# Graph attention kernel: phase B with threefold buffers, earlier loads of the spots, and fewer products of zeros

## The edit

The banks of the sums, the look-up one-hots (`look_t`) and the one-hots of the sums (`k_hot`) have three buffers in place of two; the looked-up factors use a ring of three half banks in place of four; the gathered rows are scaled into a tile of their own (`g_x`), so GpSimd no longer waits for the sum of the group before. TensorE's loop runs over groups, not pairs of groups. The spots of two steps (16 registers) are loaded at once, behind a sum and ahead of the steps that use them, twice a group; before it was eight registers, four times a group, right ahead of their use or of the look-up products. Two zero products between `clear` and the sums of each of three steps, and one in the fourth, are gone; the two at the end of each step stay.

```diff
-        onehot = [sb(f"onehot{h}", [PARTS, U, PARTS], BF16) for h in range(4)]
+        onehots = sb("onehots", [PARTS, 4 * U, PARTS], BF16)
+        onehot = [onehots[:, h * U:(h + 1) * U, :] for h in range(4)]
         onehot_t = ring("onehot_t", [PARTS, U, PARTS], F32)
-        look_t = [onehot_t[h][:, :, :].rearrange("p k m -> p (k m)").bitcast(BF16)[:, 0:U * PARTS]
-                  .rearrange("p (k m) -> p k m", m=PARTS) for h in range(2)]
+        look_t = [onehot_t[c % 2][:, :, :].rearrange("p k m -> p (k m)").bitcast(BF16)
+                  [:, c // 2 * U * PARTS:(c // 2 + 1) * U * PARTS]
+                  .rearrange("p (k m) -> p k m", m=PARTS) for c in range(3)]
...
-        k_hot = [sb("k_hot0", [PARTS, U, PARTS], F32), in_p3([U, PARTS], F32)]
+        spare = onehots[:, :, :].rearrange("p k m -> p (k m)").bitcast(F32)
+        k_hot = [sb("k_hot0", [PARTS, U, PARTS], F32), in_p3([U, PARTS], F32),
+                 spare[:, 0:U * PARTS].rearrange("p (k m) -> p k m", m=PARTS)]
+        g_x = spare[:, U * PARTS:U * PARTS + U * HID].rearrange("p (k d) -> p k d", d=HID)
...
-        bank_d = [[bank[4 + 2 * j + q][:, :].rearrange("p (k m) -> p k m", k=U // 2) for q in range(2)]
-                  for j in range(2)]
+        bank_d = [bank[4 + c][:, :].rearrange("p (k m) -> p k m", k=U // 2) for c in range(3)]
...
+        def nth(l, quad, i):
+
+            return l * (QUADS + (i % 3 == 2)) + (quad + (i // 3 + 1 + (i % 3 == 2)))
+
+        def summed(l, quad, i):
+            return k_o[i % 3], nth(l, quad, i)
+
+        def joined(l, quad, i):
+            return k_acc[i % 3], nth(l, quad, i)
+
+
+        def turned(l, quad, i):
+            if i % 3 == 0:
+                return k_onehot[0], l * (QUADS + 1) + (quad + (i // 3 + 1))
+            return k_onehot[1], l * (2 * QUADS + 1) + (quad * 2 + (2 * (i // 3) + i % 3))
...
-                        pool.wait_ge(g_o[j], l * B_BODIES + b)
...
+            spot = [[pe.alloc_register(f"pe_spot{h}_{k}") for k in range(2 * U)] for h in range(2)]
...
                def pick_rows(b, i):
-                    j, k = i % 2, b * 6 + i
+                    k = b * 3 + i
                     pe.wait_ge(*turned(l, b, i))
                     for q in range(2):
-                        if not isinstance(k, int):
-                            pe.wait_ge(k_sel, l * (2 * (K_STEPS + 1)) + (k - 2) * 2 + (q + 1))
-                        for i in range(U // 2):
+                        n = 2 * i + q
+                        if not isinstance(k, int) or n >= 3:
+
+                            pe.wait_ge(k_sel, l * (2 * (K_STEPS + 1)) + b * 6 + (n - 2))
+                        for e in range(U // 2):
                             for s in range(3):
-                                last = mm(bank_d[j][q][:, i, 0:NB], look_t[j][:, q * (U // 2) + i, :],
+                                last = mm(bank_d[n % 3][:, e, 0:NB], look_t[i % 3][:, q * (U // 2) + e, :],
                                           d3[:, s, :], start=(s == 0), stop=(s == 2))
                         last.then_inc(k_rows, 1)
 
@@ -561,44 +568,44 @@
                 def stay_busy(n):
 
                     for _ in range(n):
-                        clear(bank[0])
-
-                def sum_edges(to, hot, rows, at, ready, half):
+                        clear(bank[7])
+
+                def spots(h, at):
+
+                    pe.load(spot[h], spot_of[0:1, ds(at, 2 * U)])
+
+                def sum_edges(to, j, hot, rows, ready, half):
+                    at = [pe.snap(r, min_val=0, max_val=(U - 1) * HID)
+                          for r in spot[j // 2][j % 2 * U:(j % 2 + 1) * U]]
                     for k in range(U):
                         if k % (U // 2) == 0:
                             pe.wait_ge(ready, half + (k // (U // 2) + 1))
                         last = plus(to[:, ds(at[k], HID)], hot[:, k, :], rows[:, k, 0:HID])
                     return last
 
-                def spots(regs, at):
-                    pe.load(regs, spot_of[0:1, ds(at, U)])
-                    return [pe.snap(r, min_val=0, max_val=(U - 1) * HID) for r in regs]
-
                 pe.wait_ge(m_d, l + 1)
                 for j in range(2):
                     pick_rows(0, j)
-                mm(bank[2][:, :], zeros_b[:, 0:PARTS], zeros_b[:, :], start=True, stop=True,
-                   skip_group_check=True).then_inc(k_o[2], 1)
-                with pe.Fori(0, B_BODIES) as b:
-                    for i in range(6):
-                        k = b * 6 + i
-                        at = spots(blk[0], look_step(b, i) * U)
-                        pe.wait_ge(*joined(l, b, i - 2))
-                        clear(bank[1 + i % 2])
-                        stay_busy(2)
+                clear(bank[2]).then_inc(k_o[2], 1)
+                spots(0, 0)
+                with pe.Fori(0, QUADS) as b:
+                    m = l * QUADS + b
+                    for i in range(3):
+                        k = b * 3 + i
+                        pe.wait_ge(*joined(l, b, i - 3))
+                        clear(bank[i])
                         pe.wait_ge(k_w, l * (K_STEPS + 1) + k + 1)
-                        sum_edges(bank[1 + i % 2], k_hot[i % 2], k_x[i % 3], at, k_xs,
-                                  (l * K_STEPS + k) * 2).then_inc(k_o[i % 3], 1)
-                        if i % 3 == 1:
-                            m = l * QUADS + (b * 2 + i // 3)
-                            at = spots(blk[1], (b * 8 + (4 * (i // 3) + 3)) * U)
+                        sum_edges(bank[i], i, k_hot[i], k_x[i], k_xs, (l * K_STEPS + k) * 2).then_inc(k_o[i], 1)
+                        if i == 0:
+                            spots(1, (b * 4 + 2) * U)
+                        if i == 2:
+                            spots(0, (b * 4 + 4) * U)
                         pick_rows(b, i + 2)
-                        if i % 3 == 1:
+                        if i == 1:
                             pe.wait_ge(g_acc, m)
                             clear(bank[3])
-                            stay_busy(1)
                             pe.wait_ge(g_w, m + 1)
-                            sum_edges(bank[3], g_hot, got[i // 3], at, g_xs, m * 2).then_inc(g_o[i // 3], 1)
+                            sum_edges(bank[3], 3, g_hot, g_x, g_xs, m * 2).then_inc(g_o, 1)
                         stay_busy(2)
                 pe.sem_inc(pe_go, 1)
...
-                def scale_rows(rows, by, signal):
+                def scale_rows(to, rows, by, signal):
                     for k in range(U):
-                        last = a.activation(rows[:, k, 0:HID], rows[:, k, 0:HID], ACT.Copy, scale=by(k))
+                        last = a.activation(to[:, k, 0:HID], rows[:, k, 0:HID], ACT.Copy, scale=by(k))
                         if k % (U // 2) == U // 2 - 1:
...
                         act.wait_ge(g_got[j], (l * B_BODIES + b + 1) * GOT)
-                        scale_rows(got[j], lambda k: mask[:, ds((b * 8 + (4 * j + 3)) * U + k, 1)], g_xs)
+
+                        act.wait_ge(g_o, l * QUADS + (b * 2 + j))
+                        scale_rows(g_x, got[j], lambda k: mask[:, ds((b * 8 + (4 * j + 3)) * U + k, 1)], g_xs)
...
-                        dve.wait_ge(k_rows, l * (2 * (K_STEPS + 2)) + (k - 1) * 2)
-                    v.tensor_scalar(look_t[i % 2], k_cols[i % 3], part_f[:, :], None,
-                                    ALU.is_equal).then_inc(turned(l, b, i)[0], 1)
-
-                def look_up(j, k, at):
+                        dve.wait_ge(k_rows, l * (2 * (K_STEPS + 2)) + (k - 2) * 2)
+                    v.tensor_scalar(look_t[i % 3], k_cols[i % 3], part_f[:, :], None,
+                                    ALU.is_equal).then_inc(turned(l, b * 2, i)[0], 1)
...
-                                in1=bank_d[j][q][:, i % (U // 2), 0:NB], op0=ALU.is_equal, op1=ALU.mult,
-                                accum_out=k_weight[j][:, 0, i:i + 1])
+                                out=picked[:, e, :], in0=iota_b[:, 0:NB], scalar=col_hi[:, ds(at + e, 1)],
+                                in1=bank_d[(2 * i + q) % 3][:, e % (U // 2), 0:NB], op0=ALU.is_equal, op1=ALU.mult,
+                                accum_out=k_weight[i % 2][:, 0, e:e + 1])
...
-                    dve.wait_ge(*joined(l, b, i - 2))
-                    dve.wait_ge(*summed(l, b, i - 1))
-                    join(k_blk, bank[1 + (i - 1) % 2]).then_inc(k_acc[(i - 1) % 2], 1)
+                    dve.wait_ge(*joined(l, b * 2, i - 2))
+                    dve.wait_ge(*summed(l, b * 2, i - 1))
+                    join(k_blk, bank[(i - 1) % 3]).then_inc(k_acc[(i - 1) % 3], 1)
...
-                            dve.wait_ge(g_o[1 - i // 3], l * B_BODIES + (b + i // 3))
```

More of the change, by code:

```diff
@@ L164, in build @@
         block_of = sb("block_of", [1, TILES + AHEAD], mybir.dt.int16)
-        spot_of = sb("spot_of", [1, TILES], mybir.dt.int16)
+        spot_of = sb("spot_of", [1, TILES + 2 * U], mybir.dt.int16)
         words = p3.bitcast(I32)
@@ L266, in build @@
```

(49 more changed lines are left out.)

## What the kernel has to compute

```python
for l in range(N_LAYERS):
    f1 = jax.nn.relu(x[row] @ nb_W[l] + nb_b[l])
    f2 = jax.nn.relu(x[col] @ self_W[l] + self_b[l])
    h = jax.nn.relu(jnp.concatenate([f1, f2], axis=1) @ att1_W[l] + att1_b[l])
    log_alpha = (h @ att2_W[l] + att2_b[l])[:, 0]
    mask = jnp.clip(jax.nn.sigmoid(log_alpha) * (ZETA - GAMMA) + GAMMA, 0.0, 1.0)
    rowsum = jax.ops.segment_sum(mask, row, num_segments=n) + 1e-06
    d_inv_sqrt = jnp.clip(rowsum ** (-0.5), 0.0, 10.0)
    vals = mask * d_inv_sqrt[row] * d_inv_sqrt[col]
    x = jax.ops.segment_sum(vals[:, None] * x[col], row, num_segments=n)
    out = out + x
```

## Baseline

| what | value |
|---|---|
| median of three runs | 10440.83 us (10438.01 to 10448.54) |
| the profiled execution's own time | 10430.48 us |
| its span | 10428.7 us |
| TensorE busy | 6255.8 us (60%) |
| VectorE busy | 6494.3 us (62%) |
| ScalarE busy | 2944.1 us (28%) |
| GpSimd busy | 6172.4 us (59%) |
| granted TensorE clock, mean | 0.645 |

### Profiler output for the unedited kernel

How to read it: one execution, slowest core, us unless ns; L and a number is a source line. 1 busy time by engine, 2 the same in 40 slices (tenths; PEclk the granted TensorE clock), 3 DMA queues, 4 the chain that set the end, 5 groups by cost and what they waited for, 6 DMA issues and landing times.

```text
span 10428.7 us, 193732 instructions
## 1 busy us (share of the span) xinstructions
PE 6255.8 (60%) x45495; PEld 5445.8 (52%) x45814; DVE 6494.3 (62%) x24008; ACT 2944.1 (28%) x7919; POOL 6172.4 (59%) x6324
## 2 busy tenths in 40 slices
PE   3145555555487775555555568777555555547776
PEld 1135555555466665555555556665555555446665
DVE  8865555555567765555555556775555555557777
ACT  0021111111166662111111146664111111116665
POOL 0037777777644436777777744444777777764442
PEclk6565555555599995555555579997555555559998
DMA  0022222222533332222222353333222222253333
GB/s 20 0 52 72 71 71 72 71 72 71 77 94 96 94 91 68 72 71 72 70 72 71 71 89 93 94 96 74 71 72 71 72 71 71 71 78 97 95 94 82
DMA packets 921875, 778.07 MB, mean 75 GB/s; under 512 B 697300, under 2 KB 700660, under 8 KB 921460
## 3 DMA queue, kind: packets, MB, share of 16 engines
q0 software_dynamic: 199680, 368.45, 16.1%
q1 hardware_dynamic: 722164, 409.31, 14.7%
HBM read 620.19 MB, written 157.08 MB: 75 GB/s over the span
## 4 chain that ended last, share of the span: by engine, by line
PE 34%; POOL 24%; issue 22%; DVE 12%; DMA 6%; ACT 1%; ACTq 0%; DVEq 0%; POOLq 0%; SPq 0%
PE bank L453 13%; POOL k_hot L426 10%; POOL got L426 9%; PE bank L559 6%; PE bank L554 6%; PE bank L525 5%; POOL g_hot L426 4%; DMA got<-qx_table,index 4%; DVE acc L783 2%; DVE acc L784 2%; PE bank L515 1%; DMA k_hot<-qx_table,index 1%; DVE hidden L894 1%; DVE hidden L892 1%; DVE small L897 1%
## 5 line engine op out<-in xcount | busy, mean ns | idle before, releaser
L525 PE MATMUL bank<-p_all,onehot_t 128*128 x10032 | 2302.0, 424 | 1549.8 <-issue 1540.3
L525 PEld LDWEIGHTS bank<-p_all,onehot_t 128*128 128x128 f32 x10032 | 2187.2, 330 | 1600.8 <-issue 1600.8
L426 POOL DMA_INDIRECT got<-qx_table,index x2496 | 2388.3, 957 | 798.6 <-issue 760.2
L440 POOL DMA_INDIRECT got<-y_table,index x1248 | 1340.1, 1074 | 1752.7 <-PE bank L453 1191.0
L642 ACT ACTIVATE small<-small 128x8 f32<-128x8 f32 x624 | 130.1, 209 | 5174.6 <-DVE small L899 5174.6
L944 DVE SCALAR_TENSOR_TENSOR p_all<-iota_b,col_hi,bank 128x104 f32<-128x104 bf16 x3768 | 955.2, 319 | 833.9 <-PE bank L554 792.7
L453 PE MATMUL bank<-mask,onehot 128*128 128x3 bf16 x4992 | 667.5, 185 | 1343.8 <-DVE mask L910 1343.7
L426 POOL DMA_INDIRECT g_hot<-qx_table,index x1248 | 1197.4, 959 | 380.3 <-issue 377.8
L426 POOL DMA_INDIRECT k_hot<-qx_table,index x1248 | 1195.8, 958 | 380.4 <-issue 379.2
L453 PEld LDWEIGHTS bank<-mask,onehot 128*128 128x128 bf16 x4992 | 521.6, 104 | 1602.8 <-issue 1506.9
L559 PE MATMUL bank<-zeros_b 128*128 128x512 bf16 x2340 | 707.3, 394 | 403.2 <-issue 384.5
(11 more groups left out here) (158 smaller groups left out, 9642.8 us busy)
## 6 DMA issues: line engine op xcount, KB each, us to landing
p_all<-col_rows SPq DMA_DIRECT2D x474, 256.0 KB
kept_x<-got SPq DMA_DIRECT2D x312, 256.0 KB
k_x<-kept_x SPq DMA_DIRECT2D x312, 256.0 KB
got<-qx_table,index POOLq DMA_INDIRECT x2496
kept_x<-g_hot SPq DMA_DIRECT2D x156, 256.0 KB
p_all<-kept_x SPq DMA_DIRECT2D x156, 256.0 KB
g_hot<-qx_table,index POOLq DMA_INDIRECT x1248
k_hot<-qx_table,index POOLq DMA_INDIRECT x1248
```

The source lines that it names most:

```text
L426: pool.indirect_dma_start(got[j][:, k, :], None, qx_table, bass.IndirectOffsetOnAxis(ap=index[j][:, k:k + 1], axis=0)).then_inc(a_got[j], 16)
L440: pool.indirect_dma_start(got[j][:, k, 0:HID], None, y_table, bass.IndirectOffsetOnAxis(ap=index[j][:, k:k + 1], axis=0)).then_inc(g_got[j ...
L525: last = mm(bank_p[h][:, k, :], onehot_t[h][:, k, :], p_all[:, ds(ids[k], 1), :].rearrange("p o d -> p (o d)"), start=True, stop=True)
```

## Forecast, written ahead of the run

The prediction took TensorE to bound phase B, 156 groups of 19.2 us. Its terms, 1.7 - 0.3 - 0.2 - 0.2, gave 1.0 us a group gained, 156 us in all, and 10,285 us, range 9,960 to 10,560.

## On the chip

Run time went up by 1.7%.

The changed kernel takes 10,620.43 us (median of 8 runs, 10,615.29 to 10,625.72) against 10,442.46 us for the kernel before in the same series. The ratio is 1.017, with a 95% interval from 1.0159 to 1.0181: 178 us slower.

What follows compares the result with a forecast made beforehand.

Steps and rivals of the forecast that it cites:

- What sets the pace: In phase B TensorE sets the pace, busy 237 of 300 us; the rest is mostly issue time, 3.9 us a group.
- The price of a load: Phase B register loads: with half priced by the register, two gaps of about 2.1 us replace 3.9 us, losing 0.3 us.
- Copying registers ahead of the sums: In phase B, copying registers ahead of each sum loses its cover, an estimated loss of 0.2 us a group.
- The zero products: Seven of 17 zero products a group removed from TensorE's path in phase B, counted as 1.7 us a group gained.
- The clock: TensorE's clock in phase B, 0.96 before, has more short falls to the lower level, charged 0.2 us a group.
- The sum: Phase B terms together: 1.7 - 0.3 - 0.2 - 0.2 = 1.0 us a group gained, 156 us in all.
- The side: Whole kernel: faster, at a chance of 0.62, with 0.07 for no change and 0.31 for slower.
- The way that the prediction named to the other side: In phase B, register-priced loads leave 2.8 us or more bare, clock falls; 1.5 us more a group, 10,675 us; slower 0.31.
- The third buffers of the banks and one-hots: In phase B, they remove waits that the chain hardly shows; no size was given.

## Looking back

### Why the kernel became slower, and what the prediction had wrong

The main cause is the form of the register loads: two loads of sixteen a group in place of four of eight. Each stands behind one sum alone and leaves TensorE idle, for 2.10 and 3.14 us in a typical group of 20.4 us, and behind the longer gap its clock is at the lower level for about 6 us. With four loads of eight, one behind each sum, and all else as changed, the kernel took 10,223 us in place of 10,620 us.

- **What sets the pace, right.** The prediction held that TensorE bounds phase B, the stage that sums the weighted rows in groups of four steps, and that its unexplained idle time is the loading of registers. With one register in each load the kernel took 9,654 us, and a group 14.3 us in place of 20.4.
- **The price of a load, mis-sized.** I took half of a load's price to go by the register, so that two gaps of 2.1 us would replace 3.9 us a group. Halving the length of both loads in their places took 1.80 and 1.88 us off the two gaps, or 0.23 us a register. By that, sixteen registers cost about 3.7 us and eight 1.8 us, where the prediction had taken the visible gap of 1.4 us for the whole price of eight. A fixed part beside it was not measured; with one register in each load no gap was left. The two gaps measured 5.2 us in a typical group (4.6 us a group over 500 us, where some gaps are shorter), so this term was a loss of 0.7 us and not of 0.3. The total of 32 registers, an estimated 7.3 us a group at 0.23 us each, is the same before and after; what changed is how much of it runs under queued products. The Trainium skill, "Runtime: NRT & Kernel Launch", section "Instruction fetch mechanics", puts the register loads that the runtime adds at about 200 ns a register even in bulk; this kernel loads its own registers from SBUF, and the 0.23 us measured agrees with that size.
- **Copying registers ahead of the sums, 0.2 us charged.** Nothing of it shows: TensorE's idle time ahead of sums was 1.3 us over 24.4 groups.
- **The zero products, the step that failed together with the clock.** The prediction counted seven products removed as 1.7 us a group gained. Their removal gained nothing in the changed kernel: with the seven back in it took 10,621.63 us, without them 10,620.43. Taken out of the kernel before alone, they made it slower, 10,741 us against 10,441. They do two things that busy time doesn't show. They run while the next registers load, so that with them the 3.14 us gap was 1.3 to 2.0 us, and they hold the clock: 0.85 in place of 0.80 in the changed kernel, 0.96 in place of 0.75 in the one before.
- **The clock, right in direction, the term that was off by most.** The prediction charged 0.2 us a group for it, and the loss was about 2.1 us. A group kept TensorE busy for 15.2 us before (237 of 300 us, at 19.2 us a group) and for 15.8 us after (231 of 300 us, at 20.5), though 1.5 us of zero products were gone; at the old clock it would have been 13.7 us. In a typical group, 24 look-up products took 2.26 us in place of 1.10, three zero products 1.28 in place of 0.65, and one set of sums 2.50 in place of 1.73. That the fall comes with TensorE's idle time is shown by filling it: thirteen more zero products a group, queued ahead of the loads, brought the clock to 1.00 and the time to 10,296 us, though the loads got no shorter. What tells a gap with a fall behind it from one without is not shown: of 20 groups, 12 fell only behind the gap of about 3.1 us and eight already behind the one of about 2 us, and the kernel before without its seven products had a clock of 0.75 with no gap over 1.6 us. The prediction also leaned on phase A, at a clock of 0.52, as a stage in which TensorE mostly waits; there it is busy for 1,082 of 1,950 us. The Trainium skill, "TensorE: Matmul & The Clock Gate", section "HAM oscillation — how this bites in real kernels", describes a kernel that waits in each tile and so starts each next tile at the low clock. The trace here agrees: the look-up products behind the load that follows the first sum took 1.8 to 2.3 us in all 20 groups, where 1.3 us is their time at the full clock.
- **The sum.** Seven products at 0.22 us are 1.5 us less work, idle time rose by 0.7 us a group (3.9 to 4.6), and the clock took 2.1 us. That is 1.3 us more a group, where the prediction had 1.0 us less. The measured 178 us over 156 groups are 1.14 us; the 0.2 us between them I did not attribute.
- **The side, wrong.** The forecast was 10,285 us and faster, within 9,960 to 10,560. The way that the prediction named to the other side, loads priced by the register plus a clock that falls in part of each group, is what happened; it had been put at 10,675 us and came to 10,620.
- **The third buffers of the banks and one-hots.** The prediction gave them no weight, and they cost nothing that shows: with them, and loads of eight, the kernel is faster than before by 2.1%. How much of that is theirs, and how much is the new place of the loads, was not separated.

### What to carry to other kernels

Price a register load on the engine's own instruction stream by its number of registers, and place short loads behind work that is already queued: merging loads saved nothing here and made the gaps longer. Products of zeros on a bounding TensorE are not waste by their busy time; take out the idle gap first, then ask whether they are still needed (with one register in each load the clock stayed at 1.00 with ten of the seventeen). A change that removes work on the critical engine has to be costed at the clock that it leaves.

### What the runs showed that I had not expected

- More work made the kernel faster: thirteen added zero products in each group of the changed kernel, 10,620 to 10,296 us.
- Seven zero products a group in the kernel before, about 1.5 us of work, are worth 300 us of the whole (ratio 1.0294 without them), though there its gaps are at most 1.6 us long. So a gap of 3 us isn't needed for the clock to fall: it was 0.75 there, lower than the 0.80 with the gap of 3.14 us.
- The loads held more than I had thought: with one register in each, the changed kernel ran at 9,654 us in place of 10,620, 966 us less, and VectorE and TensorE became nearly equal bounds (142 and 140 of 150 us).
